# Audio tower on one core: order of work at the stage boundaries, split GpSimd sums, two-op layer norms

### Which function is being tuned?

```python
def tok(x, ...):
    h = relu(cnorm(conv(x, conv0_w, conv0_b, 5, 3), ...))      # four levels, the last is (64, 128, 128)
    ...
    f = transpose(h, (0, 2, 1))
    z = gelu(f @ mlp_w1 + mlp_b1); z = gelu(z @ mlp_w2 + mlp_b2)            # 128 -> 512 -> 512
    imp = sigmoid((z @ mlp_w3 + mlp_b3)[..., 0]) + TEMP
    imp = imp / sum(imp, axis=1, keepdims=True) * (T / FACTOR)
    cs = cumsum(imp, axis=1)
    p = maximum(cs[:, :, None] - arange(Tn), 0.0)
    ...                                                        # wmat: differences of p in both directions
    pooled = einsum('btn,btc->bnc', wmat, f)
    return relu(cnorm(transpose(pooled, (0, 2, 1)), ...))
h = tok(x)                                                     # (64, 128, 64)
h = h + attention(layernorm(h))                                # one head of 64
# experts: x = layernorm(h), one of 16 experts for each clip, a shared one for all
hh = relu(x @ Wi.T + bi)
for l in range(2):
    hh = relu(hh @ Ws[l].T + bs[l] + hh @ Wr[l, e].T + br[l, e] + hh)
out = h + hh @ Wo.T + bo
```

### Which lines change?

GpSimd adds the identity to the two shared matrices first and then adds the sum to the expert matrices, four at a time (one instruction and eight in place of two and one larger one). The importance of the second half has its parts placed earlier in round k = 0. Each layer norm, four `tensor_scalar` instructions before, becomes a subtraction over a broadcast mean, placed right behind the moments, and a multiplication by a broadcast scale. More MLP pieces are placed behind the variances of the draining convolution steps, and others between or behind their convolutions. `less_mean` and the new `layer_norm` are new functions; both call only what the diff shows.

```diff
@@ -291,6 +291,7 @@
 
 
 TAIL_LOADS = 9
+SUMMED = 4
 
 
 class Signals:
@@ -397,6 +398,7 @@
         self.hidden_ready = [sem(f"hidden_ready{i}") for i in range(3)]
         self.experts_in = [sem(f"experts_in{h}") for h in range(SLOTS)]
         self.out_done = sem("out_done")
+        self.centred = [sem(f"centred{i}") for i in range(2)]
         self.o_ready = sem("o_ready")
         self.stored = [sem(f"stored{h}") for h in range(SLOTS)]
 
@@ -649,9 +651,9 @@
             elif g == NG:
                 order = [gelu_ahead] * 3 + relus[:5] + [gelu_ahead] + relus[5:] + centres + [gelu_ahead]
             elif g == NG + 1:
-                order = [gelu_ahead] * 2 + relus[:2] + [gelu_ahead] * 2 + relus[2:] + centres + [gelu_ahead]
+                order = [gelu_ahead] * 3 + relus[:2] + [gelu_ahead] + relus[2:] + centres + [gelu_ahead]
             else:
-                order = relus
+                order = [gelu_ahead] * 3 + relus
             for work in order:
                 work()
 
@@ -1030,11 +1032,11 @@
             if conv1_on:
                 conv1(g, 0, fills(0))
             if g >= NG:
-                pull(ahead_steps, 2)
+                pull(ahead_steps, 0 if g == NG else 2)
             if has(g, "batch"):
                 variances(g - 1, 1 - par)
             if g >= NG:
-                pull(ahead_steps, 10)
+                pull(ahead_steps, 15 if g == NG else 14)
             if conv1_on:
                 conv1(g, 1, fills(1))
                 conv1(g, 2, fills(2))
@@ -1050,20 +1052,20 @@
             elif conv1_on:
                 pull(ahead_steps, 2)
                 conv3(g, {2: spread_next, 10: spread_next})
-                pull(ahead_steps, 1)
                 conv2(g, 0, {})
                 pull(ahead_steps, 1)
                 conv2(g, 1, {})
+                pull(ahead_steps, 1)
             elif g == NG:
                 for pieces in (0, 1, 1, 1, 1):
                     spread_next()
                     pull(ahead_steps, pieces)
                 conv3(g, {4: spread_next, 8: spread_next})
-                pull(ahead_steps, 2)
+                pull(ahead_steps, 1)
                 conv2(g, 0, {})
                 conv2(g, 1, {})
             elif g == NG + 1:
-                for pieces in (0, 3, 3):
+                for pieces in (0, 2, 2):
                     spread_next()
                     pull(ahead_steps, pieces)
                 conv3(g, {})
@@ -1241,13 +1243,15 @@
 
     def gpsimd(pool):
         pool.wait_ge(tail_loaded, 16 * TAIL_LOADS)
+        mats = wsh[:, :, 0:P]
+        nc.gpsimd.tensor_tensor(mats, mats, ident[:, :].unsqueeze(1).broadcast_to([P, 2, P]), ALU.add)\
+            .then_inc(tail_summed, 1)
+        pool.wait_ge(tail_summed, 1)
         for part in range(2):
-            shared_part = wsh[:, part, :].unsqueeze(1).broadcast_to([P, NE, EW])
-            nc.gpsimd.tensor_tensor(wx[:, part], wx[:, part], shared_part, ALU.add).then_inc(tail_summed, 1)
-        pool.wait_ge(tail_summed, 2)
-        mats = wx[:, :, :, 0:P].rearrange("p l e h -> p (l e) h")
-        nc.gpsimd.tensor_tensor(mats, mats, ident[:, :].unsqueeze(1).broadcast_to([P, 2 * NE, P]), ALU.add)\
-            .then_inc(tail_summed, 1)
+            shared_part = wsh[:, part, :].unsqueeze(1).broadcast_to([P, SUMMED, EW])
+            for e in range(0, NE, SUMMED):
+                some = wx[:, part, e:e + SUMMED, :]
+                nc.gpsimd.tensor_tensor(some, some, shared_part, ALU.add).then_inc(tail_summed, 1)
         pool.wait_ge(imp_in, 32)
         pool.wait_ge(half.ready, 2)
         for q in range(SLOTS):
@@ -1432,6 +1436,7 @@
     hidden_ready, experts_in, out_done, o_ready, stored = s.hidden_ready, s.experts_in, s.out_done, s.o_ready, s.stored
     wm_ready, halves, tail_loaded, tail_summed = s.wm_ready, s.halves, s.tail_loaded, s.tail_summed
     half, S = halves[1], SLOTS
+    centred = s.centred
 
     def front_bank(q):
         return bank[2 * W + q % W]
@@ -1447,7 +1452,7 @@
 
     rounds = range(-LAG["front"], ROUNDS + 1)
     def sync(sp):
-        sp.wait_ge(tail_summed, 3)
+        sp.wait_ge(tail_summed, 1 + 2 * NE // SUMMED)
         sp.wait_ge(s.logit_sums, NG)
 
         def fetch(q):
@@ -1560,6 +1565,8 @@
             for q in groups(k, "first"):
                 first(q)
                 yield
+            if k == 0:
+                importance_sigmoid(nc, act, half, sb)
             for q in groups(k, "experts"):
                 hidden0(q)
                 yield
@@ -1579,7 +1586,6 @@
                 queries_keys(q)
                 yield
             if k == 0:
-                importance_sigmoid(nc, act, half, sb)
                 importance_out(nc, act, half, sb, bank[W:2 * W])
 
     def vector(dve):
@@ -1644,13 +1650,17 @@
                                                      H0[:, q % S, c, :], ALU.mult, ALU.add)
             ins.then_inc(h1_ready, 1)
 
-        def layer_norm(i, H, q):
+        def less_mean(i, H, q):
+            dve.wait_ge(moments[1 + i], q + 1)
+            until(dve, norm_turned[1 + i], q - S + 1)
+            mean = mv[:, q % S, 1 + i, :, 0:1].broadcast_to([P, GS, D])
+            nc.vector.tensor_tensor(Xa[:, q % S, i], H[:, q % S], mean, ALU.subtract).then_inc(centred[i], 1)
+
+        def layer_norm(i, q):
             dve.wait_ge(invroot[1 + i], q + 1)
-            until(dve, norm_turned[1 + i], q - S + 1)
-            for c in range(GS):
-                ins = nc.vector.tensor_scalar(Xa[:, q % S, i, c, :], H[:, q % S, c, :], mv[:, q % S, 1 + i, c, 0:1],
-                                              sd[:, q % S, 1 + i, 1, c:c + 1], ALU.subtract, ALU.mult)
-            ins.then_inc(normed[1 + i], 1)
+            dve.wait_ge(centred[i], q + 1)
+            scale = sd[:, q % S, 1 + i, 1, :].unsqueeze(2).broadcast_to([P, GS, D])
+            nc.vector.tensor_tensor(Xa[:, q % S, i], Xa[:, q % S, i], scale, ALU.mult).then_inc(normed[1 + i], 1)
 
         def moments_second(q):
             moments_of(2, GS, lambda j: H1[:, q % S, j, :], h1_ready, 1.0, q)
@@ -1669,22 +1679,26 @@
             for q in groups(k, "front"):
                 features(q)
                 yield
+            if k == 0:
+                importance_add(nc, dve, half, sb, s)
             for q in groups(k, "first"):
                 moments_first(q)
+                less_mean(0, H0, q)
                 yield
             for q in groups(k, "front"):
                 moments_pooled(q)
                 yield
             for q in groups(k, "first"):
-                layer_norm(0, H0, q)
+                layer_norm(0, q)
                 yield
             if k == 0:
-                importance_add(nc, dve, half, sb, s)
+                importance_cumulate(nc, dve, half, sb)
             for q in groups(k, "second"):
                 residual(q)
                 yield
             for q in groups(k, "second"):
                 moments_second(q)
+                less_mean(1, H1, q)
                 yield
             for q in groups(k, "front"):
                 norm_pooled(q)
@@ -1693,13 +1707,11 @@
                 outputs(q)
                 yield
             for q in groups(k, "second"):
-                layer_norm(1, H1, q)
+                layer_norm(1, q)
                 yield
             for q in groups(k, "first"):
                 values(q)
                 yield
-            if k == 0:
-                importance_cumulate(nc, dve, half, sb)
 
     def tensor(pe):
         def turn_features(q):
```

### Where does the old version spend its time?

The page is one execution under the profiler, slowest core; times in us unless marked ns, Lnnn a source line. Parts: engine busy times, 40 slices in busy tenths (PEclk is TensorE's granted clock), DMA queues, the critical chain, the costliest instruction groups (busy, mean ns, idle before and its releaser), DMA issues.

```text
span 1203.0 us, 16284 instructions
## 1 busy us (share of the span) xinstructions
PE 1080.7 (90%) x5159; PEld 814.9 (68%) x5178; DVE 801.0 (67%) x1786; ACT 625.0 (52%) x1163; POOL 306.4 (25%) x758
## 2 busy tenths in 40 slices
PE   5754999999999999999999987885999999499897
PEld 4643677777777777777677665664777777378686
DVE  5996367667766677667766786646334563789983
ACT  2433455566656665566656665542334333366565
POOL 1454221222122221212222210005000522446641
PEclk9556999999999999999999999997999999889998
DMA  3453111101111211101111100011000000211222
GB/s 127 136 170 115 37 28 28 37 22 28 25 37 28 71 28 28 31 25 28 28 37 28 28 1 1 0 51 42 1 1 1 1 2 1 71 37 54 77 63 59
DMA packets 46356, 48.44 MB, mean 40 GB/s; under 512 B 14811, under 2 KB 43518, under 8 KB 43646
## 3 DMA queue, kind: packets, MB, share of 16 engines
q1 hardware_dynamic: 40626, 29.96, 8.0%
q0 software_dynamic: 5120, 17.31, 6.0%
q10 hardware_dynamic: 524, 0.12, 0.0%
HBM read 25.14 MB, written 13.63 MB: 32 GB/s over the span
## 4 chain that ended last, share of the span: by engine, by line
PE 67%; DVE 21%; ACT 5%; issue 4%; DMA 1%; POOL 1%; ACTq 0%; another core or an unknown queue 0%; DVEq 0%; POOLq 0%
PE bank L937 26%; PE bank L1363 16%; PE bank L961 11%; PE bank L919 5%; DVE Xa L1651 3%; PE bank L986 3%; DVE A L759 2%; PE bank L997 2%; DVE st L1589 2%; DVE ps L728 2%; PE bank L1376 1%; DVE A L1319 1%; DVE red L715 1%; DVE mv L1593 1%; DVE rr L827 1%
## 5 line engine op out<-in xcount | busy, mean ns | idle before, releaser
L937 PE MATMUL bank<-A,wc 128*128 128x512 f32 x1536 | 413.7, 406 | 0.0
L937 PEld LDWEIGHTS bank<-A,wc 128*128 128x128 f32 x1536 | 292.4, 190 | 74.1 <-ACT sq L583 11.7
L759 DVE SCALAR_TENSOR_TENSOR A<-bank,A 128x512 fp32r<-128x512 f32 x256 | 171.7, 682 | 139.5 <-ACT A L570 139.2
L570 ACT ACTIVATE A<-bank 128x512 fp32r<-128x512 f32 x256 | 149.8, 599 | 133.0 <-PE bank L919 128.5
L1363 PE MATMUL bank<-A,R 128*128 128x512 f32 x768 | 189.2, 400 | 19.8 <-DVE A L1321 15.2
L1363 PEld LDWEIGHTS bank<-A,R 128*128 128x128 f32 x768 | 146.5, 192 | 52.0 <-DVE A L1321 12.5
L961 PE MATMUL bank<-A,wc 128*128 128x512 f32 x576 | 155.5, 409 | 1.4 <-DVE A L790 1.4
L581 ACT ACTIVATE Y<-bank,bc 128x512 f32<-128x512 f32 x112 | 77.0, 688 | 123.4 <-PE bank L937 88.3
L919 PE MATMUL bank<-R,W 128*128 128x512 f32 x256 | 107.3, 422 | 33.0 <-DMA R<-scratch 25.3
L961 PEld LDWEIGHTS bank<-A,wc 128*128 128x128 f32 x576 | 109.6, 190 | 26.6 <-DVE A L790 2.3
L1275 ACT ACTIVATE Y<-bank,cols 128x512 f32<-128x512 f32 x64 | 44.0, 688 | 137.3 <-PE bank L1363 137.1
(11 more groups left out here) (160 smaller groups left out, 1440.1 us busy)
## 6 DMA issues: line engine op xcount, KB each, us to landing
scratch<-S SPq DMA_DIRECT2D x44, 256.0 KB, 2.2
R<-scratch POOLq DMA_DIRECT2D x64, 176.0 KB, 3.3
GW<-wx SPq DMA_DIRECT2D x64, 129.0 KB, 2.2
R<-scratch POOLq DMA_DIRECT2D x64, 88.0 KB, 3.6
xs<-in_xpad SPq DMA_DIRECT2D x1, 2562.5 KB, 9.8
wx<-in_wr SPq DMA_DIRECT2D x1, 2064.0 KB
out<-O SPq DMA_DIRECT2D x16, 128.0 KB, 2.1
wraw<-in_wconv SPq DMA_DIRECT2D x1, 1024.0 KB, 5.0
```

The lines of the kernel that those rows point to most:

```text
L570: nc.scalar.activation(A0[:, slot, 0, r, 1:T1 + 1], P0[r % 2][:, :], ACT.Relu).then_inc(h0_high, 1)
L759: nc.vector.scalar_tensor_tensor(A0[:, slot, 1, r, 1:T1 + 1], P0[r % 2][:, :], 0.0, A0[:, slot, 0, r, 1:T1 + 1].bitcast(F32), ALU.max, ALU ...
L937: mm = nc.tensor.matmul(CONV[s % 2][:, :], wc1[:, w, tap, :], A0[:, s % 2, x, r, o:o + T1], start=(n == 0), stop=(n == 23))
```

### How long did it take before?

| what | value |
|---|---|
| time, median of 3 (lowest to highest) | 1205.38 us (1205.25 to 1208.02) |
| the profiled execution's own time, its span | 1204.8 us, 1203.0 us |
| busy share of the span: PE, DVE, ACT, POOL | 90%, 67%, 52%, 25% |
| chain that ended last, by engine | PE 67%, DVE 21%, ACT 5%, issue 4% |
| PE busy from 836 to 960 us (MLP alone) | 123.66 of 124.00 us |
| PE and DVE busy from 1078 to 1160 us (rounds of the tail) | 73.36 and 75.42 of 82.00 us |
| granted TensorE clock, 712 to 737, 785 to 799, 816 to 836 us | 0.93, 1.00, 0.76 |
| granted TensorE clock, 836 to 960, 1024 to 1052, 1052 to 1078 us | 0.98, 0.87, 0.83 |
| PE waits from 696 to 835 us, as listed in the view of waits | 4.9 + 4.3 + 3.3 + 3.2 + 1.4 us |
| cast of the MLP split, L1319, mean of 64 | 639 ns |
| three VectorE instructions of that split on the chain at 818.28, 822.15, 826.74 us | 3.85, 4.59, 8.28 us |
| layer norms, L1651, share of the chain from 560 us to the end (643 us) | 6.0% |
| a group of 8 layer-norm instructions starting at 1105.01 us (128x64 each) | 1.87 us |
| two VectorE additions 128x256 (L1662) starting at 1091.61 us | 0.79 us |
| GpSimd pooling weights from 1091.54 to 1094.61 us, one instruction each | 1.07, 0.66, 1.09, 0.78 us |
| last part of the importance on VectorE (L1144 to L1152), 1049.01 us on | 2.2 us to its end at 1051.21 |

### What did the forecast say?

TensorE was taken to bound the drain and MLP, VectorE the tail. Savings of 10 us (sums), 6 (drain), 4 (importance) and 7 (norms) made 27 us: 1178 us, range 1168 to 1192.

### Faster or slower?

Run time went down by 4.0%.

The changed kernel takes 1157.73 us (1157.07 to 1158.21) against 1205.59 us, a ratio of 0.9599 (95% interval 0.9582 to 0.9615). The profiled execution took 1157.36 us, its span is 1155.5 us.

What follows compares the result with a forecast made beforehand.

Steps and rivals of the forecast that it cites:

- four terms: Expert sums minus 10 us, drain minus 6, second half's importance minus 4, layer norms minus 7; together 27 us.
- the price of a round's norms: Tail: two wide instructions of 0.4 us per group, 1.6 us; half meets GpSimd; about 1.3 us less in six rounds.
- Layer norms: Tail: second norm takes 4.14 us beside GpSimd's pooling weights, a first alone 1.87; wide instructions save 7 us.
- Drain: TensorE's waits sum to 17.1 us; pieces put there are later work, gelus and splits come no sooner; minus 6 us.
- Sums of the experts: MLP: VectorE's splits get turns between GpSimd's smaller additions; TensorE's 12.07 us wait shrinks to 2 us; minus 10 us.
- Importance: Second half: VectorE waits 2.94 us for scores behind a 2.2 us running sum; moving parts forward gives minus 4 us.
- The wait for the logits: Second half's importance: the parts moved forward cost their own time and a short wait for the logits.
- strongest way to a slower end: Wide two-operand instructions each wait for a GpSimd instruction, adding 25 us; drain only moves waits; 1212 us; slower 0.03.

### Why the time fell by 48 us and not by 27

The main cause of the 47.9 us is that TensorE waits less in the drain and at the sums of the experts. Between the first MLP piece and the fourth sum of logits the kernel is 26.1 us shorter: TensorE waits 20.5 us less, and the same matmuls take 5.6 us less at a higher clock. The layer norms save 16 to 17 us in the tail, mainly because their VectorE instructions no longer wait for GpSimd's pooling weights. The earlier importance saves about 5.5 us.

The direction was right, and each of the four parts gained, but each of the four terms was too small. About 10 of the 21 us that were missed are in the norms, 6 in the drain, 4 in the sums of the experts. Two steps failed: the price of a round's norms, and TensorE's slower clock behind its waits, which the forecast put at nothing.

**Layer norms, the largest miss: 7 us forecast, about 17 us measured.** The forecast put a round's two second norms at 1.6 us instead of 4.14, halved the difference because half of the new instructions would still meet GpSimd's pooling weights, and so took 1.3 us off a tail round, in six rounds. With the old norms put back alone the kernel took 1175.0 us against 1157.7, and a round 20.66 us against 17.85. The step that failed is the price of a round's norms. Before, two pairs of norms took 1.87 us alone and 4.15 us beside GpSimd, 6.0 us. After, they take four subtractions of 0.42 us and twice 0.75 us, 3.2 us. That is 2.8 us less, and VectorE, busy for 75.42 of 82.00 us in these rounds before, passes it on in full. The subtractions stand in front of the weights and do not meet them. The multiplications come back to back just as one of GpSimd's instructions ends: the weights meet the second norms in five rounds (not six), and the multiplications wait in one of them only (1.71 us against 0.75). That they fall on this moment in the other four was not part of the forecast and is partly luck.

That it is mainly the waiting beside GpSimd and less the number of instructions, two comparisons show. Without GpSimd's weights, left out for groups 4 to 15, the old norms took 1160.1 us and the new 1153.9: the distance falls from 17.3 to 6.2 us. With both wide instructions at the late place the kernel took 1170.5 us: fewer and wider instructions alone bring 4.5 us of the 17, the earlier place of the subtraction the rest. The Trainium skill says in "SBUF — State Buffer", section "Who interferes with whom", that VectorE and GpSimd share a pair of ports that one of them holds for a whole instruction while the other waits; that `tensor_scalar` can take it in a two-port mode; and that a VectorE instruction with two SBUF inputs contends with a GpSimd instruction that reads SBUF. The traces agree: the same eight instructions take 4.15 us with the weights and 1.88 without, and a wide subtraction that finds an instruction of 1.09 us running takes 1.26 us against 0.42.

**Drain: 6 us forecast, 11.9 us between the first MLP piece and the third sum of logits.** The forecast said that the gelus and splits that TensorE waits for would come no sooner. For the first gelu that was so, 7.41 us after the first piece in both traces, but TensorE has more convolution matmuls in front of it now and waits 0.51 us instead of 3.33. Further on it was wrong: the results of the three variances come 5.0, 5.5 and 7.7 us sooner after the first piece than before. TensorE's idle time in this stretch fell from 17.1 to 8.7 us. The other 3.5 us are its clock, which the forecast had not priced: the same matmuls (336 and 337 records) keep it busy for 82.19 and 78.72 us. Before, the clock falls behind the waits of 3.33, 3.06 and 4.26 us, and not behind one of 3.17 us; after, the whole stretch is at 2.4 GHz. Granted clock and busy time, before and then after (columns: stretch, length, PE, PEld, DVE, ACT and POOL busy us, PEclk, DMA share, GB/s):

```profile
712.13:811.44 99.31, 82.19 (x336) 57.81 (x339) 62.93 (x107) 53.28 (x74) 5.70 (x24) 0.95 0.04 13
720.00:724.00 4.00, 3.72 (x9) 2.94 (x10) 3.37 (x7) 1.83 (x4) 1.12 (x2) 0.57 0.00 0
774.00:778.00 4.00, 4.00 (x13) 2.79 (x13) 1.52 (x3) 2.74 (x4) 0.00 (x0) 0.63 0.00 0
800.00:802.00 2.00, 2.00 (x6) 1.62 (x5) 0.00 (x0) 1.97 (x3) 0.00 (x0) 0.50 0.00 0
811.44:840.63 29.19, 17.12 (x70) 12.60 (x70) 20.57 (x10) 5.89 (x9) 17.06 (x3) 0.77 0.14 53
```

```profile
713.94:801.38 87.44, 78.72 (x337) 54.24 (x340) 62.96 (x107) 52.63 (x74) 5.70 (x24) 1.00 0.01 1
801.38:816.36 14.98, 14.98 (x70) 11.31 (x69) 5.33 (x10) 5.89 (x9) 2.53 (x3) 1.00 0.51 183
```

A clock of 0.50 is a stretch at 1.2 GHz, and one of 0.57 or 0.63 is mostly there. With the old drain put back alone the kernel took 1170.4 us, with runs from 1165.4 to 1173.5 that are longer the lower their mean granted clock, so the drain's worth is known to be 9 to 13 us and no closer.

**Sums of the experts: 10 us forecast, 14.2 us between the third and fourth sum of logits.** The forecast left 2 us of TensorE's 12.07 us wait; nothing was left of it. GpSimd's eight additions took 1.36 us each and not 1.1, but VectorE's splits got through between them. (The identity's addition took 0.73 us, as forecast, though the rate that the forecast took it from gives 0.5.) The other 2.1 us are the clock again: the same 70 matmuls kept TensorE busy for 17.12 us and now for 14.98, and behind the wait ten took 4.44 us where ten now take 2.45. How much the sums are worth depends on the drain: with the old sums and the old importance put back under the new drain, the wait is 5.72 us and the stretch is 7.3 us longer, because the MLP stands elsewhere when the weights land. The 14.2 us are therefore the worth of sums and drain together.

**Importance: 4 us forecast, 5.4 to 5.6 us measured.** With its parts at the old places the first three tail rounds are 5.6 us longer. By the other way, rounds 0 and 1 take 46.5 us before and 41.2 us with only the norms put back, 5.4 us. Before, TensorE sat idle for 10.80 us until the running sum was done, and ran the scores behind it in 2.55 us, 1.53 in other rounds, at the lower clock:

```profile
1051.26 0.42 PE L1160 MATMUL bank<-ident,cs 32*128 32x32 f32 x2 [10.80 <-DVE cs L1152]
1051.62 2.55 PE L1764 MATMUL bank<-QK 64*128 64x128 f32 x16
```

After, VectorE ends the running sum early and reaches the scores without a wait:

```profile
1012.32 0.42 DVE L1154 TENSOR_TENSOR_SCAN cs<-ones,imp 32x128 f32<-32x128 f32 x1
...
1021.27 0.67 DVE L1636 TENSOR_REDUCE mx<-bank 128x4 f32<-128x512 f32 x1
```

VectorE's wait of 2.94 us is gone, and the last part of the importance takes 1.5 us instead of 2.2. VectorE's further waits in that round fall from 2.4 to 1.0 us, which the forecast did not count. Together that is 5.0 us. The wait for the logits that the forecast feared did not come: the addition of the logits starts as VectorE reaches it, 0.1 us behind the two fills.

In the forecast's strongest way to a slower end, wide instructions with two SBUF operands wait for a whole GpSimd instruction each. They do wait, as the kernel with both at the late place shows, but the mean of the 64 there is under 0.6 us and, as the change places them, 0.42 and 0.45 us. The 1212 us of that case do not come out of the forecast's own terms: 1205.4 less 10 and 4 for sums and importance plus 25 is 1216.

The parts give 11.9 + 14.2 + 1.3 + 21.9 - 1.8 = 47.5 us of span; of the tail's 21.9 us, 5.4 to 5.6 are the importance and the rest is that of the norms.

### What carries over to other kernels?

- Where VectorE and GpSimd both work on SBUF, look up what stands beside each group of VectorE instructions, and take the difference of one group's time with and without GpSimd beside it as the price. Moving the part that needs no late result to a place without GpSimd was worth more here (12.8 us) than making it wide (4.5 us).
- When an engine is busy through a whole loop, price a change by all its instructions in a round, also those that only get shorter away from the contended place, and multiply by the rounds.
- Price a wait of TensorE by its length and by the matmuls behind it that run at the lower clock: here 12.07 us of wait and 2.1 us of slower matmuls.
- Two changes at neighbouring places share their gain: the stretch of the sums became 14.2 us shorter, and with the old sums put back under the new drain only 7.3 us longer.

### What was not expected of the hardware?

- Two wide VectorE instructions with no semaphore between them went through together in 0.75 us beside GpSimd's back-to-back instructions, and GpSimd's next instruction took 1.09 us for 0.66. Where each multiplication follows its own subtraction and waits at a semaphore for it, four took 3.4 us beside the same GpSimd work, not twice 0.75.
- GpSimd's powers over two columns (128x2, 0.70 us each) show no such effect: in the kernel before, eight norm instructions start at 1105.01 us, a power runs beside them from 1105.24 to 1105.94, and they take 1.87 us, as they do without the weights.
